# Four layers on one core: attention layers load x ahead of their weights, and the last layer keeps sixteen pairs of row buffers

**Profile.** How to read it: one execution, slowest core, us unless ns; L and a number is a source line. 1 busy time by engine, 2 the same in 40 slices (tenths; PEclk the granted TensorE clock), 3 DMA queues, 4 the chain that set the end, 5 groups by cost and what they waited for, 6 DMA issues and landing times. The chain is left out here.

```text
span 3394.2 us, 60198 instructions
## 1 busy us (share of the span) xinstructions
PE 2891.7 (85%) x19160; PEld 2156.5 (64%) x19160; DVE 2155.1 (63%) x5261; ACT 1816.8 (54%) x3453; POOL 1626.5 (48%) x1752
## 2 busy tenths in 40 slices
PE   4999999999996666399999939999999999996575
PEld 3677777767764555399999924555555555546565
DVE  4667676676764444544444428888888888864566
ACT  2555555555563333166666626666666666652244
POOL 5455464554633777678888841122122122014466
PEclk8999999999997788699999969999999999995588
DMA  4556656565543566678888852323323322204432
GB/s 97 121 97 129 115 100 134 96 129 111 104 83 119 188 206 204 207 136 143 145 145 145 141 127 72 87 64 82 88 64 82 88 63 63 51 23 162 135 107 84
DMA packets 271532, 385.04 MB, mean 113 GB/s; under 512 B 36478, under 2 KB 218239, under 8 KB 262016
## 3 DMA queue, kind: packets, MB, share of 16 engines
q1 hardware_dynamic: 213248, 292.27, 36.8%
q0 software_dynamic: 57984, 88.91, 13.0%
HBM read 197.54 MB, written 180.88 MB: 111 GB/s over the span
## 5 line engine op out<-in xcount | busy, mean ns | idle before, releaser
L535 ACT ACTIVATE l_probs<-l_ps_exp 128x512 f32<-128x512 f32 (+1 forms) x1792 | 944.0, 570 | 641.2 <-PE l_ps_exp L389 638.0
L366 PE MATMUL l_ps_max<-l_k_stack,l_q_stack 126*128 126x512 f32 (+3 forms) x2048 | 754.8, 388 | 45.3 <-DMA l_k_stack<-l_k_stacked 22.7
L740 DVE TENSOR_REDUCE l_row_max<-l_ps_max 128x1 f32<-128x512 f32 x1024 | 661.5, 682 | 131.9 <-PE l_ps_max L366 125.6
L389 PE MATMUL l_ps_exp<-l_q_stack,l_k_stack 128*128 128x512 f32 (+3 forms) x2048 | 696.5, 382 | 11.1 <-ACT l_probs L535 10.5
L366 PEld LDWEIGHTS l_ps_max<-l_k_stack,l_q_stack 126*128 126x128 f32 x2048 | 394.6, 193 | 187.8 <-DVE l_row_max L740 88.3
L413 PE MATMUL l_ps_o<-l_probs,l_v_ones 128*32 128x512 f32 (+3 forms) x4096 | 465.7, 527 | 24.0 <-POOL l_probs L790 11.7
L2154 POOL DMA_INDIRECT x_sum<-e_y_tile,e_x_tile x272 | 422.7, 1554 | 118.9 <-issue 76.6
L389 PEld LDWEIGHTS l_ps_exp<-l_q_stack,l_k_stack 128*128 128x128 f32 x2048 | 370.6, 191 | 131.8 <-ACT l_probs L535 62.7
L790 POOL TENSOR_SCALAR_AFFINE_SELECT l_probs<-l_probs 128x384 f32<-128x384 f32 (+1 forms) x512 | 198.0, 411 | 333.0 <-ACT l_probs L535 333.0
L1905 POOL DMA_INDIRECT e_sorted_rows<-e_x_rows,e_positions x256 | 279.1, 1090 | 99.8 <-issue 76.2
L754 DVE TENSOR_REDUCE l_row_max<-l_ps_max 128x1 f32<-128x384 f32 (+1 forms) x512 | 302.2, 613 | 2.5 <-PE l_ps_max L369 2.3
(11 more groups left out here) (322 smaller groups left out, 6669.1 us busy)
## 6 DMA issues: line engine op xcount, KB each, us to landing
l_q_stack<-l_q_stacked SPq DMA_DIRECT2D x384, 128.0 KB, 4.8
e_x_tile<-e_sorted_rows SPq DMA_DIRECT2D x272, 138.0 KB
l_q_stacked<-l_q_parts SPq DMA_DIRECT2D x32, 1024.0 KB, 4.5
l_k_stack<-l_k_stacked SPq DMA_DIRECT2D x192, 128.0 KB, 7.2
l_x_terms<-x_sum SPq DMA_DIRECT2D x48, 512.0 KB, 6.0
l_k_stacked<-l_k_parts SPq DMA_DIRECT2D x16, 1024.0 KB, 4.8
e_x_tile<-e_sorted_rows SPq DMA_DIRECT2D x72, 132.0 KB, 2.2
l_x_to_turn<-x SPq DMA_DIRECT2D x16, 512.0 KB, 4.6
```

What stands on the lines that cost most here:

```text
L366: mm = pe.matmul(m_ps[:, m_bank(("max", n)), col:col + w], qs[0:MAX_ROW, hm, qb * P:(qb + 1) * P], kr, start=True, stop=not causal)
L389: mm = pe.matmul(e_ps[:, e_bank(s, bk), col:col + w], kr, qs[:, s, q0:S], start=True, stop=True)
L535: act.activation(probs[:, g % 2, j, c * S:c * S + width[c]], e_ps[:, e_bank(s, c), 0:width[c]], ACT.Exp, scale=SCALE).then_inc(e_exped, 1)
L740: dve.tensor_reduce(col, m_ps[:, m_bank(("max", n)), :], AX.X, ALU.max).then_inc(m_reduced, 1)
```

**Old kernel.**

- median of 3 executions: 3397.43 us (3391.53 to 3397.48)
- profiled execution: 3396.11 us, span 3394.2 us
- busy share of the span: PE 85%, DVE 63%, ACT 54%, POOL 48%
- last two of 40 slices (3224 us to the end): PE 7 and 5 tenths, POOL 6 and 6, granted clock 8 and 8 tenths
- first weight load issued, first attention layer: 0.80 us
- first weight load issued, second attention layer: 1975.28 us

**Computes.**

```python
x = L0_attn_x                                   # [16, 512, 256] float32
x = _layernorm(x + _L0_attn_ref(x, ...))        # 16 heads of 16, rotary positions, causal mask
x = _layernorm(x + _L0_ffn_ref(x, ...))         # 16 experts, top 4 of each token, and a shared one
x = _layernorm(x + _L1_attn_ref(x, ...))        # 16 query heads, one key and value head, no mask
x = _layernorm(x + _L1_ffn_ref(x, ...))         # 8 experts, the best one of each token

def _L1_ffn_ref(x, gate_w, w_gate, w_up, w_down):
    logits = x @ gate_w.T
    sel, rw = jnp.argmax(logits, -1), jax.nn.sigmoid(jnp.max(logits, -1))
    for e in range(8):
        xs = x * (rw * (sel == e))[:, None]
        out = out + (xs @ w_up[e].T) * jax.nn.silu(xs @ w_gate[e].T) @ w_down[e].T
    return out
```

**Patch.** The separate weight block of the attention layers goes. SyncE, inside the main block, issues the first load of x (in the second attention layer, all three terms of it), then the identity, then the weights, then the other constants. ScalarE makes the hi parts and VectorE the lo parts ahead of their loops; TensorE waits for the constants at b = -2 and for the split weights at the first projection, and ScalarE, VectorE and GpSimd wait for the constants ahead of their loops. VectorE's fill of the key stack moves from b = -2 to b = -1. In the last layer `SLOTS` is 16 in place of 8.

```diff
--- before.py
+++ after.py
@@ -101,41 +101,33 @@
         self.hi_done = ctx.enter_context(nc.semaphore("weights_hi"))
         self.lo_done = ctx.enter_context(nc.semaphore("weights_lo"))
 
-    def load(self, specs, stage, constants, const_landed):
-
-
-        landed, hi_done, lo_done, SLOTS, first = self.landed, self.hi_done, self.lo_done, self.SLOTS, self.n
-        self.n = first + len(specs)
-        jobs = list(enumerate(specs, first))
-
-        def staged(n, like):
-            dims = list(like.shape[1:])
-            flat = stage[n % SLOTS][:, 0:int(np.prod(dims))]
-            return flat if len(dims) == 1 else flat.rearrange("p (a b) -> p a b", a=dims[0])
-
-        with self.nc.Block() as block:
-            @block.sync
-            def _(sp):
-                for n, (src, hi, lo) in jobs:
-
-                    if n - first >= SLOTS:
-                        sp.wait_ge(lo_done, n - SLOTS + 1)
-                    sp.dma_start(staged(n, src), src).then_inc(landed[n % SLOTS], DMA)
-                for dst, src in constants:
-                    sp.dma_start(dst, src).then_inc(const_landed, DMA)
-                sp.wait_ge(const_landed, DMA * len(constants))
-
-            @block.scalar
-            def _(act):
-                for n, (src, hi, lo) in jobs:
-                    act.wait_ge(landed[n % SLOTS], DMA * (n // SLOTS + 1))
-                    act.activation(hi, staged(n, src), ACT.Copy).then_inc(hi_done, 1)
-
-            @block.vector
-            def _(dve):
-                for n, (src, hi, lo) in jobs:
-                    dve.wait_ge(hi_done, n + 1)
-                    dve.tensor_tensor(lo, staged(n, src), hi, ALU.subtract).then_inc(lo_done, 1)
+    def begin(self, specs, stage):
+
+        self.first, self.stage = self.n, stage
+        self.n = self.first + len(specs)
+        self.jobs = list(enumerate(specs, self.first))
+
+    def staged(self, n, like):
+        dims = list(like.shape[1:])
+        flat = self.stage[n % self.SLOTS][:, 0:int(np.prod(dims))]
+        return flat if len(dims) == 1 else flat.rearrange("p (a b) -> p a b", a=dims[0])
+
+    def load(self, sp):
+        for n, (src, hi, lo) in self.jobs:
+
+            if n - self.first >= self.SLOTS:
+                sp.wait_ge(self.lo_done, n - self.SLOTS + 1)
+            sp.dma_start(self.staged(n, src), src).then_inc(self.landed[n % self.SLOTS], DMA)
+
+    def hi_parts(self, act):
+        for n, (src, hi, lo) in self.jobs:
+            act.wait_ge(self.landed[n % self.SLOTS], DMA * (n // self.SLOTS + 1))
+            act.activation(hi, self.staged(n, src), ACT.Copy).then_inc(self.hi_done, 1)
+
+    def lo_parts(self, dve):
+        for n, (src, hi, lo) in self.jobs:
+            dve.wait_ge(self.hi_done, n + 1)
+            dve.tensor_tensor(lo, self.staged(n, src), hi, ALU.subtract).then_inc(self.lo_done, 1)
 
 
 def attention_layer(nc, sems, weights, passed, name, causal, x_in, x_out, w_qkv, b_qkv, w_out, b_out, tables, ident_in):
@@ -303,12 +295,13 @@
 
 
         stage = [probs.rearrange("p a b c -> p (a b c)")[:, i * 1024:(i + 1) * 1024] for i in range(WeightLoads.SLOTS)]
-        weights.load([
+        weights.begin([
             (w_qkv[0], *[w.rearrange("p c n -> p (c n)") for w in wqk]),
             *([(w_qkv[1], *[w.rearrange("p c n -> p (c n)") for w in wv])] if causal else []),
             (w_out, *[w.rearrange("p c n -> p (c n)") for w in wo]),
-        ], stage, [(ident[:], ident_in), (bqk[:], b_qkv[0]), (bo[:], b_out),
-                   *([(cs[:], tables[0]), (bv[:], b_qkv[1])] if causal else [])], const_landed)
+        ], stage)
+        constants = [(ident[:], ident_in), (bqk[:], b_qkv[0]), (bo[:], b_out),
+                     *([(cs[:], tables[0]), (bv[:], b_qkv[1])] if causal else [])]
 
         def m_emptied(use):
 
@@ -341,8 +334,12 @@
                         free[kept] = emptied
                         return (x1_ps if which == "x1" else x0_ps)[:, 0, :]
 
+                    if b == -2:
+                        pe.wait_ge(const_landed, DMA * len(constants))
                     for s in range(H):
                         g, j = divmod(s, GH)
+                        if b == -2 and s == QK_AT[0]:
+                            pe.wait_ge(weights.lo_done, weights.n)
 
 
                         bm, hm = (b, s + LEAD) if s + LEAD < H else (b + 1, s + LEAD - H)
@@ -600,6 +597,8 @@
                                 dst, n = kf[:], KV
                             act.activation(dst, x0_ps[0:n, 0, :], ACT.Identity, bias=bqk[0:n, i:i + 1]).then_inc(qk_evac, 1)
 
+                weights.hi_parts(act)
+                act.wait_ge(const_landed, DMA * len(constants))
                 for b in range(FIRST, NB + 1):
                     body(b)
 
@@ -704,9 +703,8 @@
                                                   mv[:, 2 * i:2 * i + 2, 1:2].rearrange("p t e -> p (t e)"),
                                                   LN_EPS, None, ALU.add).then_inc(var_made, 1)
 
-                    if isinstance(b, int) and b == -2:
+                    if isinstance(b, int) and b == -1:
                         dve.memset(ks[:].bitcast(F32), -1.0).then_inc(ks_filled, 1)
-                    if isinstance(b, int) and b == -1:
 
                         dve.wait_ge(const_made, CONSTS)
 
@@ -753,6 +751,8 @@
                                     dve.wait_ge(m_scored, n + 1)
                                     dve.tensor_reduce(col, m_ps[:, m_bank(("max", n)), 0:(qb + 1) * P], AX.X, ALU.max).then_inc(m_reduced, 1)
 
+                weights.lo_parts(dve)
+                dve.wait_ge(const_landed, DMA * len(constants))
                 for b in range(FIRST, NB + 1):
                     body(b)
 
@@ -857,6 +857,7 @@
                                 pool.tensor_tensor(yo[:, half], yo[:, half], spread(rstd[:, half], [[1, 2], [0, D]]),
                                                    ALU.mult).then_inc(y_normed, 1)
 
+                pool.wait_ge(const_landed, DMA * len(constants))
                 for b in range(FIRST, NB + 1):
                     if b == -2:
                         pool.memset(qs[:].bitcast(F32), 0.0).then_inc(const_made, 1)
@@ -884,7 +885,7 @@
                                 for r in range(2):
                                     sp.dma_start(qs[MAX_ROW + r:MAX_ROW + r + 1, gt * GH:(gt + 1) * GH, :].bitcast(F32),
                                                  mh[:, r, :].bitcast(F32)).then_inc(max_landed, DMA)
-                        if causal and s == 1 and exists(b + 2):
+                        if causal and s == 1 and exists(b + 2) and b > -2:
                             at(sp, xt_turned, (b + 2) * KC)
                             sp.dma_start(xn[:], rows(x_in[0], b + 2)).then_inc(xn_landed, DMA)
                         if not causal and s == 6 and exists(b + 4):
@@ -930,6 +931,12 @@
                 if not causal:
                     for n in range(TERMS):
                         sp.dma_start(terms[:, n], rows(x_in[n], 0)).then_inc(xn_landed, DMA)
+                if causal:
+                    sp.dma_start(xn[:], rows(x_in[0], 0)).then_inc(xn_landed, DMA)
+                sp.dma_start(constants[0][0], constants[0][1]).then_inc(const_landed, DMA)
+                weights.load(sp)
+                for dst, src in constants[1:]:
+                    sp.dma_start(dst, src).then_inc(const_landed, DMA)
                 for b in range(FIRST, NB + 1):
                     body(b)
                 sp.wait_ge(stored, NB * DMA)
@@ -944,7 +951,7 @@
     ALL_ROWS = E * REGION + E * P
     BLOCK = KC * 2 * P + D
     HI, LO = 0, BLOCK
-    PAD, SLOTS = 8, 8
+    PAD, SLOTS = 8, 16
     CB = 2
     CT = CB * TB
     CHUNKS = NB // CB
```

**Forecast.** The prediction took row buffers to bind the last layer's tile stage and loads of x the attention layers' starts: 27.6 + 8 + 4 = 39.6 us, from 3397.4 to 3358 us, range 3346 to 3373.

**Outcome.** Faster: a run takes 0.96% less time than it did.

| | before | after |
|---|---|---|
| median | 3395.1 us | 3362.19 us |
| lowest and highest of 4 executions | 3391.53 to 3397.48 us | 3358.13 to 3365.93 us |
| after over before | | 0.9904, 95% interval 0.9888 to 0.9919 |
| span of the profiled execution | 3394.2 us | 3364.2 us |

The change saves 32.9 us by the medians, 28 to 38 us by the interval; 3358 us was forecast, 39.6 us less. Of the 30.0 us between the two profiled spans, 6.2 us are gained before the first rstd of the last layer and 23.9 us in its tile stage.

A forecast was written before the change was run, and what follows sets the result against it.

The forecast's parts named there:

- The buffers: Last layer's tile stage: eight row buffers make loads wait for stores; with sixteen GpSimd's own sequence binds, 27.6 us less.
- The way back to the stores: Last layer's tile stage: ScalarE, taking the new tile's hi part before an older pair's normalisation, passes the load's wait on.
- The size of the tile stage: Last layer, GpSimd's first to last rstd: 35 steps of 3.88 us, 135.8 us instead of 163.4, 27.6 us less.
- The forecast's way to end slower: Sixteen pairs' loads delay store landings, 12 us more; constants' wait eats the starts' gains: about 3409 us; slower given 0.02.
- The starts of the attention layers: Loads of x bind at the starts; issuing them earlier saves 8 us in the first layer and 4 us in the third.
- the first layer: Start of the first attention layer: x issued first, ahead of the weight block, gains 7.7 us; taken as 8 us.
- the third layer: Start of the third layer: terms issued 5.3 us after the first weight load; GpSimd waits for constants, so 4 us gained.

**Why the prediction was right in direction and mechanism, and 7 us too large.**

**The main cause.** The time fell by 32.9 us (ratio 0.9904, 0.9888 to 0.9919) mainly because in the last layer TensorE no longer waits for tile loads that are held up by stores. With the buffers alone changed from eight to sixteen, the kernel took 3369.6 us against 3398.4 us before; with the new start of the attention layers alone it took 3393.0 us. From GpSimd's first rstd to its last the tile stage fell from 163.4 us to 139.5 us.

**The buffers: right.** The claim was that with eight buffers a load waits for the store of the pair eight places earlier, that this wait comes back to the stores through the engines' fixed order, and that with sixteen GpSimd's own round of 3.88 us binds instead. The traces bear out each part: TensorE waited 20 times and 35.5 us for tile loads, which the kernel after does not do, and GpSimd's waits for VectorE, the first pair's apart, went from 28.7 to 4.4 us. By the order of the code five of the eight pairs are at work between their load and their store, so the loop of store, load and compute advances only three pairs a turn. One such turn in the chain of waits of the kernel before (start us, us, what), 14.05 us from store to store with two other pairs stored between them, 4.68 us a pair:

```profile
3344.27 2.12 DMA out<-e_y_out,e_x_tile
3348.32 2.32 DMA e_x_tile<-e_sorted_rows
3353.33 0.76 DVE e_stats L1383 x2
3358.32 2.52 DMA out<-e_y_out,e_x_tile
```

Ten buffers make that five pairs a turn, and were as fast as sixteen: 3363.9 us against 3362.2 us. The loop was short of a few places; depth beyond ten buffers, to ride out late transfers, was not what mattered. That GpSimd binds now is shown by adding to it: one more power (the instruction that makes rstd) for each of the 36 pairs cost 24.8 us, where each round grew by 0.68 us.

The Trainium skill, in Perfetto Trace Analysis, Optimization Strategy, says that the same gap coming back on the engine that should be saturated can mean too few buffers for the next tile. The traces here agree, with 22 waits of GpSimd for VectorE before and 5 after; they add that two more buffers were enough, where the change gave eight.

**The way back to the stores: half right.** The prediction named ScalarE, which takes a new tile's hi part ahead of an older pair's normalisation. In the rows the wait runs on through VectorE: the new tile's lo part, which needs the hi part, stands ahead of an older pair's statistics (39.8 us of waiting), and GpSimd's rstd, which needs those, stands ahead of the stores of the pair before, as in the turn above. Both orders can pass the wait on; the one that GpSimd was seen to wait for is VectorE's. Its 12 waits put down to ScalarE's normalisation were 0.3 us at most, the gap that stands before a second store anyway.

**The size of the tile stage: 27.6 us forecast, 23.9 us measured.** The term took the fastest round, 3.88 us, for all 35 steps. The mean round after is 3.99 us, 3.7 us more over the stage. ScalarE now waits 57.6 us in total for stores to land, 31 times, since there are only two output buffers. Most of these waits end before GpSimd needs the result. Where a store took 4.36 us to land instead of 2.40 us, the normalisation started late, VectorE with it, and GpSimd stood 0.90 us:

```profile
3293.81 4.36 DMA out<-e_y_out,e_x_tile
3298.76 0.58 ACT e_y_out L1218
...
3302.05 0.77 DVE e_stats L1390 x2
3303.45 0.72 POOL e_rstd L1448
```

These are rows of the chain of waits of the kernel after (start us, us, what). The forecast's way to end slower was just this, store landings beyond the slack of the two output buffers, with about 5 us for each pair. It is there three times, 0.24, 0.86 and 0.90 us, 2.0 us in all. About as much, another 2.0 us, lies in four rounds (the 8th, 12th, 16th and 29th) whose gap before the first store is 0.84 to 1.26 us instead of 0.54 us, as in this row of GpSimd in order of time:

```profile
3276.10 1.04 POOL L1456 DMA_INDIRECT out<-e_y_out,e_x_tile  x1 [1.26 <-issue]
```

The same four rounds have these gaps, 0.83 to 1.26 us, in the kernel before and in every other run here, so neither the number of buffers nor a late landing makes them. The profile names nothing that GpSimd waited for there, and the cause stays open. A third output buffer was not tried.

**The starts of the attention layers: 12 us forecast, 3.7 to 10.5 us measured.** This is the step that was mis-sized most: 5.4 us by the medians of the kernel with this part alone. For the first layer the forecast let the earlier issue of x, 7.7 us, carry through whole and put TensorE's new wait for the constants at nothing. The first transposition came only 2.60 us earlier, at 9.77 instead of 12.37 us, because TensorE now waits for all five constants and the last of them lands only then, behind x and the weights; x itself, issued at 0.80 us, took 4.1 us to land. Another 2.67 us came from moving VectorE's 6.88 us fill of the key stack behind the split of x: 5.27 us in all up to the first projection, 8 us forecast. In the third layer 4 us were forecast, and from the layer's first transfer to its first projection 27.75 us became 25.70 us, 2.05 us less. The forecast had the cause there, GpSimd's wait for constants queued behind terms and weights, and took 1.3 us off for it. The wait took 2.4 us off the 5.3 us by which the terms were issued earlier (the first sum came 9.16 instead of 12.09 us after the first transfer), and the forecast did not see that the sums would run beside VectorE's split: they took 2.69 and 2.67 us instead of 2.34 us each.

What the starts are worth at the end is known only to the interval of the timed executions, because the first layer as a whole varies more. In four profiled executions with the new attention code the second layer's first transfer was issued between 1033.2 and 1043.6 us, in two with the old code at 1046.0 and 1047.4 us. Why one code gives 10 us of spread was not looked into.

**What to carry to other kernels.**

Count a buffer ring by what is in work: with N buffers and k pairs between a pair's load and its store, the loop of store, load and compute moves on N - k pairs a turn, and the ring is large enough once turn over (N - k) is below the pace of the slowest engine. Here 14 us over 3 was too slow against 3.88 us, 14 us over 5 was enough, and more bought nothing. Only 8, 10 and 16 buffers were run; by the count nine (14 us over 4, an estimated 3.5 us) would do too, which no run shows. When a load is moved to the front, look at what its first user also waits for: a single wait for all constants gave back most of the 7.7 us by which x was issued earlier.

**What the runs showed of the hardware.**

VectorE and GpSimd held each other up at the start of the third layer. The lo part of the output weights, two inputs of 128 x 512, took 0.68 us there in the kernel before; in the kernel after it took 2.83 us, from 1980.33 to 1983.16 us, while GpSimd's first sum of 128 x 1024 ran from 1979.92 to 1982.61 us; that is 2.28 us up to the end of GpSimd's instruction and 0.55 us after it. The Trainium skill, in SBUF — State Buffer, SBUF: two separate sides, describes a port pair that VectorE (with two SBUF inputs, against a GpSimd instruction that reads SBUF) and GpSimd hold in turn for a whole instruction, the other standing still meanwhile. The 2.83 us agree with that.

The sequence that now binds has nearly fixed parts: an indirect store of 128 rows holds GpSimd for 0.97 to 1.04 us, mostly with 0.30 to 0.54 us idle before it, and a power over two elements for each partition takes 0.70 to 0.76 us. With the offset, 0.20 us, and short gaps, the two stores and one rstd come to 3.88 us for each pair.
